# The rounded copy of the layer-1 adapter moves from VectorE to ScalarE

## The diff under test

The cast of `lora1_g` into `lora_b1_s[HIGH]`, and the wait for the gathers before it, leave VectorE's list and stand in ScalarE's, behind the rounded copy of the layer-0 experts and ahead of `high_m1(2, 0)`. VectorE waits for `lora_b1_high`, as before, and subtracts.

```diff
@@ -756,6 +756,9 @@
             copy(g0[:, 0:SIDE], banks[BANK_OF[F_G0]][:, 0:SIDE]).then_inc(prep_high, 1)
             act.wait_ge(exp_b_in, 16)
             copy(exp_b0_s[HIGH][:, :, :].rearrange("p c n -> p (c n)"), exp_b_n[:, 0, :]).then_inc(exp_b0_high, 1)
+            act.wait_ge(lora1_gathered, 16 * B)
+            copy(lora_b1_s[HIGH][:, :, :, :], lora1_g[:, :, 1, :, :].rearrange("p b c r -> p c r b")
+                 ).then_inc(lora_b1_high, 1)
             high_m1(2, 0)
             high_u0(0, 0)
             high_u0(0, 1)
@@ -1044,9 +1047,6 @@
             dve.tensor_copy(m0[1][:, :, 0:SIDE], m0[0][:, :, 0:SIDE]).then_inc(m0_copied, 1)
             low_g0()
             sum_m1(2, 0)
-            dve.wait_ge(lora1_gathered, 16 * B)
-            dve.tensor_copy(lora_b1_s[HIGH][:, :, :, :], lora1_g[:, :, 1, :, :].rearrange("p b c r -> p c r b")
-                            ).then_inc(lora_b1_high, 1)
             dve.wait_ge(lora_b1_high, 1)
             low(lora_b1_s[LOW][:, :, :, :], lora1_g[:, :, 1, :, :].rearrange("p b c r -> p c r b"),
                 lora_b1_s[HIGH][:, :, :, :]).then_inc(lora_b1_low, 1)
```

## What the kernel has to compute

```python
def _L1_cond_ref(x, adapter_indices, W, lora_A, lora_B):
    base_out = jnp.einsum('bsi,io->bso', x, W)
    A = lora_A[adapter_indices]
    Bm = lora_B[adapter_indices]
    xr = jnp.einsum('bsi,bir->bsr', x, A)
    lora_out = jnp.einsum('bsr,bro->bso', xr, Bm)
    return base_out + lora_out * SCALING
...
x = x + _L0_ffn_ref(_L0_cond_ref(x, ..., itok_B_0_4), ...)   # top-1 of 8 experts
x = x + _L1_ffn_ref(_L1_cond_ref(x, itok_B_0_15, ...), ...)  # top-2 of 8 experts, and a base weight
```

## The kernel as it stood

| | |
|---|---|
| median of 3 runs | 92.06 us (91.48 to 92.1) |
| profiled execution, its time | 92.09 us |
| its span | 90.3 us |
| granted TensorE clock, mean | 1.0 |
| PE busy | 85.2 us (94%) |
| VectorE (DVE) busy | 54.7 us (61%) |
| ScalarE (ACT) busy | 32.1 us (36%) |
| GpSimd (POOL) busy | 24.2 us (27%) |
| chain that ended last, by engine | PE 89%, DVE 6% |
| gather into `lora1_g`, one of 8: issue to landing | 64 KB, median 3.3 us |

### Profiler output for the unedited kernel

The page is one execution under the profiler, slowest core; times in us unless marked ns, Lnnn a source line. Parts: engine busy times, 40 slices in busy tenths (PEclk is TensorE's granted clock), DMA queues, the critical chain, the costliest instruction groups (busy, mean ns, idle before and its releaser), DMA issues.

```text
span 90.3 us, 1708 instructions
## 1 busy us (share of the span) xinstructions
PE 85.2 (94%) x578; PEld 82.7 (92%) x578; DVE 54.7 (61%) x208; ACT 32.1 (36%) x93; POOL 24.2 (27%) x50
## 2 busy tenths in 40 slices
PE   5999999999799999999999999999999999999950
PEld 5987999999699999999999999999999999998940
DVE  0032999359674871529399468559549489458670
ACT  5173886832214730331334140416130415222200
POOL 7996012999941004504000200400200200000000
PEclk9999999999999999999999999999999999999999
DMA  2999999942520049930004603030003021000324
GB/s 24 351 367 360 377 404 371 249 166 85 139 66 0 0 131 297 198 59 4 0 0 109 240 7 116 0 116 0 0 0 116 7 75 44 0 0 0 116 90 143
DMA packets 7018, 10.90 MB, mean 121 GB/s; under 512 B 738, under 2 KB 4322, under 8 KB 7010
## 3 DMA queue, kind: packets, MB, share of 16 engines
q1 hardware_dynamic: 7010, 10.80, 37.5%
HBM read 7.70 MB, written 2.10 MB: 109 GB/s over the span
## 4 chain that ended last, share of the span: by engine, by line
PE 89%; DVE 6%; issue 1%; ACT 0%; DVEq 0%
PE acc L382 50%; PE layer L463 8%; PE layer L382 6%; PE acc L437 5%; PE bank_x_u L558 4%; PE bank_x_u L382 3%; PE layer L415 3%; PE layer L374 2%; DVE lora_b_s L813 2%; PE acc L528 1%; PE bank_gated L374 1%; PE bank_x_u L374 1%; DVE lora_b_s L1048 1%; PE layer L474 1%; PE bank_gated L415 1%; PE bank_x_u L424 1%
## 5 line engine op out<-in xcount | busy, mean ns | idle before, releaser
L382 PE MATMUL acc<-m_b,x_t 128*128 128x408 f32 x84 | 17.6, 352 | 0.0
L382 PEld LDWEIGHTS acc<-m_b,x_t 128*128 128x128 f32 x84 | 15.1, 188 | 0.0
L382 PE MATMUL acc<-cat_w_s 128*128 128x392 f32 (+1 forms) x78 | 13.6, 323 | 0.0
L382 PEld LDWEIGHTS acc<-cat_w_s 128*128 128x128 f32 x78 | 12.0, 188 | 0.3
L382 PE MATMUL acc<-m_a,x_t 128*128 128x256 f32 x84 | 12.2, 284 | 0.0
L382 PEld LDWEIGHTS acc<-m_a,x_t 128*128 128x128 f32 x84 | 11.2, 190 | 0.1
L320 POOL CAST m_b<-lora_g 128x64 fp32r<-128x64 f32 x8 | 2.6, 327 | 28.9 <-PE acc L382 28.9
L463 PE MATMUL layer<-m,x_t 128*128 128x168 f32 x64 | 10.3, 306 | 0.0
L813 DVE TENSOR_TENSOR cat_w_s<-cat_w_n,cat_w_s 128x512 fp32r<-128x512 f32 (+2 forms) x9 | 5.9, 693 | 6.8 <-ACT cat_w_s L681 6.8
L463 PEld LDWEIGHTS layer<-m,x_t 128*128 128x128 f32 x64 | 9.4, 190 | 0.1
L681 ACT ACTIVATE x_t<-x_f 128x512 fp32r<-128x512 f32 x8 | 5.1, 632 | 8.4 <-DVE x_f L899 8.2
(11 more groups left out here) (110 smaller groups left out, 151.9 us busy)
## 6 DMA issues: line engine op xcount, KB each, us to landing
x_t<-in_x_turned_dram SPq DMA_DIRECT2D x4, 512.0 KB, 4.3
cat_w_n<-in_cat_w_dram SPq DMA_DIRECT2D x4, 452.0 KB, 5.1
out_dram<-y SPq DMA_DIRECT2D x7, 256.0 KB, 2.0
w_cat_n<-in_w_cat_dram SPq DMA_DIRECT2D x4, 340.5 KB, 8.0
g_stack<-g SPq DMA_DIRECT2D x3, 196.0 KB, 4.9
cat_w_n<-in_cat_w_dram SPq DMA_DIRECT2D x1, 512.0 KB, 9.5
lora_a_g<-in_lora_a_dram SPq DMA_DIRECT2D x8, 64.0 KB, 2.0
exp_b_n<-in_exp_b_dram SPq DMA_DIRECT2D x1, 512.0 KB, 8.6
```

Source lines behind the costliest of these rows:

```text
L382: last = pe.matmul(dst, left[a], right[b], start=start and n == 0, stop=stop and n == 2, skip_group_check=True)
```

## Measured

Change in run time: -1.1%.

| | before | after |
|---|---|---|
| median of ten runs each | 91.61 us (91.48 to 92.1) | 90.94 us (90.03 to 91.39) |
| ratio to before, 95% interval | | 0.9893 (0.986 to 0.9926) |
| profiled execution, its time and span | 92.09, 90.3 us | 90.98, 89.2 us |
| VectorE, ScalarE busy | 54.7, 32.1 us | 53.2, 33.2 us |
| chain that ended last, by engine | PE 89%, DVE 6% | PE 93%, DVE 2% |

A later comparison of the same two kernels gave 0.9918 (0.9877 to 0.9959). The kernel is faster by 0.7 to 1.0 us. A ratio counts only the fast runs, those within 1.5% of the shortest of their kernel, and so isn't the quotient of the two medians, which is 0.9927 here. The median of before, 92.06 us from three runs, came down to 91.61 with ten and lies between 91.37 and 91.48 in the later comparisons; its single times run from 90.69 to 92.3.

The account below looks back on a forecast made before the run. The prediction took PE to bound the kernel, except where DVE's cast and subtraction delay the transposes of `u0`. Recovering all but about 0.05 of 0.85 us gave 92.06 - 0.8 = 91.26, expected 91.3 us, range 90.9 to 92.0.

Parts of the forecast that it names:

- The place: Before the transposes of `u0`, the chain leaves PE for DVE; PE then goes on almost without a stop, gaining 0.8 us.
- ScalarE in time: ScalarE's adapter copy: gathers land near 19.4, copy costs 0.62 to 1.3 us, ready at 20.0 to 20.7, needed by 21.1.
- The rival: Gathers land only near 20.9, strided copy takes 1.3 us, transposes start near 24.25; kernel takes 92.35 us.
- the level from which the sum starts: Whole kernel: the time before the change, 92.06 us, from which 0.8 us was subtracted.
- The size of the hole: PE before the transposes of `u0`: they start some 0.85 us late, all recovered but about 0.05.
- A cost: VectorE's chain: the cast takes 0.95 us, the subtraction 1.69 us, from near 21.1 to near 22.8.

## Review

### Why the prediction was right in its place and started from too high a level

- **The main cause of the outcome.** In the kernel before, TensorE's transposes of `u0` wait for VectorE, which has the cast and the subtraction of `lora_b1` ahead of the low parts of `u0`, and both of these stand still behind subtractions of GpSimd. Alone they take 0.60 + 1.07 = 1.67 us; in three profiles of before they took 1.02 + 1.69, 1.31 + 1.68 and 1.28 + 1.68 us. The transposes so started 1.61, 1.88 and 1.86 us after the matmuls ahead of them, and 0.83 us after the change. With the cast left on VectorE and only GpSimd made to wait until VectorE was through, the kernel took 0.9886 (0.9846 to 0.9926) of the time before; the change itself 0.9893 (0.986 to 0.9926). So the cast's own 0.6 us isn't what this hole in TensorE's work is made of; the meetings with GpSimd are. Both of them count: with only GpSimd's second subtraction moved back, the transposes started 1.25 us after the matmuls, and the kernel took 0.9961 (0.993 to 0.9992).
- **The place: right.** The prediction said that the chain leaves TensorE only at this point, that TensorE would then go on almost without a stop, and that all of it would reach the end. Behind the transposes every profiled kernel took 66.0 to 66.4 us. With only the low parts of `u0` put ahead of the subtraction, the kernel took 0.9912 (0.9873 to 0.995) of before; with two unused casts in VectorE's list, 1.006 (1.0022 to 1.0097).
- **ScalarE in time: not quite, and without harm.** The gathers were said to land near 19.4 and the copy to be ready at 20.0 to 20.7 us, ahead of VectorE's sum of `m1`, the instruction before its subtraction. ScalarE stopped waiting for the gathers at 19.78, copied for 1.12 us, and was done at 20.90, 0.12 us after the sum; in the second profile of the kernel after VectorE waited 0.61 us for the copy, and ScalarE's next instruction began some 0.45 us late. VectorE was nevertheless through before the second part of `u0` came, in both. The rival, a copy ready at 22.2, didn't come about.
- **The step that failed: the level from which the sum starts.** The prediction subtracted 0.80 us from 92.06 us, the median of three runs, two of which lay at the upper end of what this kernel does. With ten runs its median was 91.61, and the kernel after took 90.94. So the 91.3 us forecast, 0.76 us below 92.06, stands only 0.3 us below the level that was measured, against 0.67 between the medians. From 91.61 the same subtraction gives 90.81 us, 0.13 from the measured time. The time lay within the range of 90.9 to 92.0, but next to its lower end. Part of the scatter lies ahead of the change: the first part of a profiled execution, up to the six matmuls, took from 21.3 to 23.8 us.
- **The size of the hole: right for the one profile, small for the kernel.** The prediction took 0.85 us from one profile and recovered 0.80 of them; by the start of the transposes it was 1.61 - 0.83 = 0.78 us there. The other two profiles of before give 1.05 and 1.03 us, so the mean of the three is 0.95. The measured ratios, 0.9893 and 0.9918, stand for 0.98 and 0.75 us of 91.6 and 91.5, each with an interval of 0.3 to 0.4 us to either side: they don't tell 0.80 from 0.95.
- **A cost that was wrong and did no harm.** The prediction took 0.95 us for the cast and 1.69 us for the subtraction as what they cost. Alone they take 0.60 and 1.07; the rest was waiting for GpSimd. The subtraction was said to run from 21.1 for 1.69 us, to 22.8. It ran from 20.94 to 22.08. As the second part of `u0` only came from ScalarE at 22.62, it made no difference here. Had the prediction seen the wait, it would have shown that even the kernel before needn't have a hole.

On the standstill itself: in three profiles of before, VectorE's subtraction ended 0.81 to 0.85 us after GpSimd's did, in the first profile of after also 0.85 us; with GpSimd made to wait it took 1.07 us from its own start. When VectorE's started first by 0.20 us, GpSimd's was the long one (1.69 us). The Trainium skill's page "SBUF — State Buffer", section "Who interferes with whom", states that a VectorE instruction with two inputs in SBUF contends with a GpSimd instruction that reads SBUF, that a cast contends with GpSimd when it runs in a two-port mode, and that whoever issues first has the shared ports for the whole instruction while the other blocks fully. The traces agree for the subtraction, in both orders, with the numbers above. The cast was held up too, 1.02 to 1.31 us against 0.60; in which mode it ran, no run shows.

### What to carry to other kernels

Before you move an instruction off an engine, find out what it costs alone: if VectorE's record is much longer than that of a like instruction and one of GpSimd's ends in the middle of it, the duration may be a wait, as it was here, and reordering GpSimd may buy the same time. Here one wait on GpSimd, or two lines swapped on VectorE so that what TensorE waits for comes first, gave what the move to ScalarE gave. Where single runs scatter by 1.5 us and the change is worth 0.9, take the sum from differences within a trace, more than one if possible, and the base from more than three runs.

### What the runs showed of the hardware

- ScalarE's copy of the adapter, 128x512 read with the sample as innermost index, took 1.12 to 1.14 us in five profiles, against 0.62 us for its straight copy of as many elements; VectorE's same strided cast took 0.60 us alone. That the stride makes ScalarE's difference is likely, but no run changes the stride alone.
- Time in which an instruction waits for the other engine stands inside its record, as a longer duration and not as idle time before it: 1.68 and 1.69 us against 1.07 for VectorE's subtraction, 0.94 against 0.24 us for GpSimd's small cast.
- Which of two engines gets ahead can differ from execution to execution of one program, and the pair of instructions then shows a different one of the two as long: 1.79 on VectorE beside 1.39 on GpSimd, or 1.06 beside 1.69 us. In the second case the cast ahead of the subtraction had begun 1.54 us after GpSimd's instruction and met nothing, in the first 0.49 us after it. How often either course comes is open, as each measurement has one profile.
